# Routing of a row in one turn of the attention loop in place of two, with all its scatters in one turn

**Profile.** One profiled execution on the slowest core, in us unless ns is written; L12 is line 12 of the kernel. 1 busy time (PEld: TensorE's weight loads), 2 busy tenths in 40 slices (PEclk: granted clock), 3 DMA queues, 4 the chain that ended last, 5 costly groups with the idle time before them and its releaser, 6 DMA issues.

```text
span 809.3 us, 14480 instructions
## 1 busy us (share of the span) xinstructions
PE 647.5 (80%) x3986; PEld 425.6 (53%) x3986; DVE 490.7 (61%) x1402; ACT 431.6 (53%) x1284; POOL 335.7 (41%) x430
## 2 busy tenths in 40 slices
PE   4988899999999997820577576189999999987786
PEld 3867678878887785420233233135444444434554
DVE  5236557887788877440333333366777776658995
ACT  1444465456645664100233332248888888866786
POOL 6011013776777656556577776521221220001210
PEclk9999899999999999665678987559999999999998
DMA  9589000000000000010599997520101100000000
GB/s 303 173 259 360 9 8 16 16 15 29 15 15 15 23 22 16 15 39 1 145 237 245 248 242 155 142 79 27 53 28 52 52 0 0 1 1 14 26 32 33
DMA packets 48630, 63.98 MB, mean 79 GB/s; under 512 B 10257, under 2 KB 38225, under 8 KB 48465
## 3 DMA queue, kind: packets, MB, share of 16 engines
q1 hardware_dynamic: 38352, 54.02, 20.6%
q0 software_dynamic: 10240, 9.52, 7.0%
HBM read 45.86 MB, written 17.65 MB: 78 GB/s over the span
## 4 chain that ended last, share of the span: by engine, by line
PE 48%; issue 17%; ACT 11%; DMA 10%; DVE 7%; POOL 6%; DVEq 0%; POOLq 0%; ACTq 0%; SPq 0%
PE PS L439 8%; PE PS L450 6%; PE PS L487 5%; DMA XG<-routed,GI 5%; PE PS L673 4%; PE PS L475 4%; DMA summed<-OS,SI 4%; PE PS L668 4%; PE PS L652 3%; PE PS L465 3%; POOL slots L1558 2%; ACT WGU L1420 2%; ACT FA L1449 2%; PE PS L696 1%; PE PS L572 1%
## 5 line engine op out<-in xcount | busy, mean ns | idle before, releaser
L1558 POOL DMA_INDIRECT slots<-tok,where x128 | 128.8, 1006 | 48.0 <-issue 34.2
L1540 POOL TENSOR_TENSOR rstd<-veps,negroot 128x1 f32<-128x1 f32 x48 | 29.4, 612 | 238.5 <-DVE veps L1105 128.1
L1063 DVE TENSOR_REDUCE nm<-PS 128x8 f32<-128x1024 f32 x64 | 78.3, 1224 | 40.5 <-PE PS L652 40.4
L1438 ACT ACTIVATE P<-PS 128x512 f32<-128x512 f32 x128 | 75.0, 599 | 34.4 <-PE PS L673 33.1
L1323 ACT ACTIVATE P<-PS,nmx 128x128 f32<-128x128 f32 x256 | 90.1, 383 | 5.4 <-DVE nmx L895 5.0
L439 PE MATMUL PS<-xnT,NV 128*128 128x128 f32 x512 | 66.2, 292 | 7.4 <-ACT BD L1308 7.4
L439 PEld LDWEIGHTS PS<-xnT,NV 128*128 128x128 f32 x512 | 65.5, 208 | 9.2 <-ACT xnT L1304 8.6
L561 PE MATMUL PS<-CO,XG 128*128 128x128 f32 x64 | 17.0, 357 | 60.4 <-DMA XG<-routed,GI 60.4
L1621 POOL DMA_INDIRECT summed<-OS,SI x32 | 51.0, 1592 | 24.3 <-DVE OS L1030 9.4
L450 PE MATMUL PS<-BD,MID 128*128 128x256 f32 x256 | 60.2, 379 | 0.0
L487 PE MATMUL PS<-NV,MID 128*128 128x256 f32 x256 | 59.0, 384 | 0.0
(11 more groups left out here) (195 smaller groups left out, 1421.6 us busy)
## 6 DMA issues: line engine op xcount, KB each, us to landing
WGU<-wgu SPq DMA_DIRECT2D x32, 384.0 KB, 4.2
NV<-summed SPq DMA_DIRECT2D x32, 256.0 KB, 3.0
WD<-wd SPq DMA_DIRECT2D x32, 192.0 KB, 5.0
FA<-fold_a SPq DMA_DIRECT2D x8, 576.0 KB, 3.8
summed<-YS SPq DMA_DIRECT2D x1, 4224.0 KB
FB<-fold_b SPq DMA_DIRECT2D x8, 384.0 KB, 3.1
routed<-XR SPq DMA_DIRECT2D x16, 160.0 KB, 1.8
summed<-YS SPq DMA_DIRECT2D x1, 2176.0 KB
```

Of the source, the lines that this page charges most:

```text
L1063: nc.vector.tensor_reduce(nm[:, g * KV:g * KV + KV], PS[:, g % 2 * 2:g % 2 * 2 + 2, :].rearrange("p a (k t) -> p (a k) t", t=128), AX.X, A ...
L1438: nc.scalar.activation(PE1[:, kv, :], bank[4 + kv % 2], ACT.Exp, scale=SCALE1).then_inc(e_ready, 1)
L1558: nc.gpsimd.indirect_dma_start(slots, bass.IndirectOffsetOnAxis(ap=where[:, u, k:k + 1], axis=0), tok[:, u, :], None, bounds_check=E * CAP ...
```

**Timings so far.**

| what | us |
|---|---|
| median of three runs | 803.12 (801.89 to 805.41) |
| the profiled execution, own time | 811.15 |
| its span in the profile | 809.3 |
| TensorE busy in the span | 647.5 (80%) |
| VectorE busy | 490.7 (61%) |
| ScalarE busy | 431.6 (53%) |
| GpSimd busy | 335.7 (41%) |
| scatters (L1558), 128 of 1006 ns | 128.8 |

**Reference program.**

```python
x = x + _L0_xattn_ref(_layernorm(x), ctx, ...)      # 16 heads, 128 keys
x = x + _L0_ffn_ref(_layernorm(x), gate_w, ...)

logits = x @ gate_w.T                                # per token, 64 experts
probs = softmax(logits)
w, sel = top_k(probs, 8)
w = w / sum(w)
oh = one_hot(sel, 64)
pos = sum(cumsum(oh, axis=0) * oh, -1) - 1           # place of the token in its expert
valid = pos < 64                                     # capacity of an expert
...
xin = zeros(...).at[eid, slot].set(x[tok])
```

**Modification.** TensorE computes logits and places of row b-2 in the same turn: the transposes of the normalised row come after the first turned probabilities, the logits after the first scores, the places after the contexts. `project` waits for the places of the row before it, which are now counted in the same turn. VectorE normalises for the routing right after the first half of the probabilities, reads the logits and chooses ahead of the maxima, and reads places, weighs and writes indices at the end of its list. ScalarE computes the routing's exponentials ahead of those of the scores. GpSimd issues the eight scatters of row b-3 in one turn: four after the root for the routing, four at the end. The pipeline has one turn less behind the last row.

```diff
 # TensorE: project(b)
                 since(pe, x1_ready, b)
-                since(pe, place_read, b - 1)
+                since(pe, place_read, b)
 # TensorE: route_places(b, u)
                 pe.wait_ge(sel_ready, b + 1)
-                pe.wait_ge(x1_ready, min(b + 2, B) if isinstance(b, int) else b + 2)
+                pe.wait_ge(x1_ready, b + 1)
 # TensorE: attend(b, u)
-                ask, back, rows, route, place = turn_has(b, 1, -1, 2, -2, -3)
+                ask, back, rows, route = turn_has(b, 1, -1, 2, -2)
                 if ask:
                     queries(b + 1, 1 - u)
                 if back:
                     turn_probs(b - 1, 1 - u, 0, ask)
+                if route:
+                    route_rows(b - 2, u)
                 if ask:
                     scores(b + 1, 1 - u, 0)
+                if route:
+                    route_logits(b - 2)
                 if back:
                     turn_probs(b - 1, 1 - u, 1, ask)
-                if route:
-                    route_rows(b - 2, u)
                 if ask:
                     scores(b + 1, 1 - u, 1)
                 if back:
                     contexts(b - 1, 1 - u)
-                if place:
-                    route_places(b - 3, 1 - u)
                 if route:
-                    route_logits(b - 2)
+                    route_places(b - 2, u)
                 if rows:
                     turn_rows(b + 2, u)
                 if back:
                     project(b - 1)
...
-            for b in range(B - 2, B + 3):
+            for b in range(B - 2, B + 2):
 # VectorE: attend(b, u)
                 if cur:
                     normalise(b, u, 0)
+                if added:
+                    route_normed(b - 2, u)
                 if back:
                     probs_turned(b - 1, 0)
                 if first:
                     stats(b + 3, 1 - u)
-                if added:
-                    route_normed(b - 2, u)
                 if cur:
                     normalise(b, u, 1)
-                if rows:
-                    normed(b + 2, u)
                 if back:
                     probs_turned(b - 1, 1)
+                if added:
+                    read_logits(b - 2, u)
+                    choose(b - 2, u)
                 if ask:
                     maxima(b + 1, 1 - u, 0)
-                if place:
-                    read_places(b - 3, 1 - u)
-                if added:
-                    read_logits(b - 2, u)
+                if rows:
+                    normed(b + 2, u)
                 if ask:
                     maxima(b + 1, 1 - u, 1)
-                if place:
-                    weigh(b - 3, 1 - u)
-                    places(b - 3, 1 - u)
                 if added:
-                    choose(b - 2, u)
+                    read_places(b - 2, u)
+                    weigh(b - 2, u)
+                    places(b - 2, u)
 # ScalarE: attend(b, u)
                 if back:
                     contexts(b - 1)
+                if routed:
+                    route_exp(b - 2, u)
                 if ask:
                     exps(b + 1, 1 - u, 0)
                 if rows:
                     rows_turned(b + 2, u)
                 if ask:
                     exps(b + 1, 1 - u, 1)
-                if routed:
-                    route_exp(b - 2, u)
 # GpSimd: attend(b, u)
-                added, first, cur, placing, placed = turn_has(b, -2, 3, 0, -3, -4)
+                added, first, cur, placing = turn_has(b, -2, 3, 0, -3)
                 if added:
                     pool.wait_ge(var2_ready, b - 1)
                     nc.gpsimd.tensor_tensor(rstd[:, 2, :], veps[:, 2, :], negroot[:, :],
                                             ALU.pow).then_inc(rstd2_ready, 1)
+                if placing:
+                    scatter(b - 3, 1 - u, 0)
                 if first:
                     root(b + 3, 1 - u)
...
-                if placed:
-                    scatter(b - 4, u, 1)
                 if placing:
-                    scatter(b - 3, 1 - u, 0)
+                    scatter(b - 3, 1 - u, 1)
```

More of the change, by code:

```diff
@@ L951, in attend @@
             def attend(b, u):
-                added, cur, first, rows, back, ask, place = turn_has(b, -2, 0, 3, 2, -1, 1, -3)
+                added, cur, first, rows, back, ask = turn_has(b, -2, 0, 3, 2, -1, 1)
                 if added:
@@ L965, in attend @@
                     stats(b + 3, 1 - u)
-                if added:
-                    route_normed(b - 2, u)
                 if cur:
                     normalise(b, u, 1)
+                if back:
+                    probs_turned(b - 1, 1)
+                if added:
+                    read_logits(b - 2, u)
+                    choose(b - 2, u)
+                if ask:
+                    maxima(b + 1, 1 - u, 0)
                 if rows:
                     normed(b + 2, u)
[L972 to L975, removed]
-                if place:
-                    read_places(b - 3, 1 - u)
-                if added:
-                    read_logits(b - 2, u)
                 if ask:
                     maxima(b + 1, 1 - u, 1)
-                if place:
-                    weigh(b - 3, 1 - u)
-                    places(b - 3, 1 - u)
                 if added:
-                    choose(b - 2, u)
+                    read_places(b - 2, u)
+                    weigh(b - 2, u)
+                    places(b - 2, u)
             dve.wait_ge(ld_x, 16)
@@ L1005, in _ @@
                 ch.leave(B // 2 - 4)
-            for b in range(B - 4, B + 3):
+            for b in range(B - 4, B + 2):
                 attend(b, b % 2)
@@ L1595, in _ @@
                 ch.leave(B // 2 - 4)
-            for b in range(B - 4, B + 4):
+            for b in range(B - 4, B + 3):
                 attend(b, b % 2)
```

**After the run.** New time over old: 1.0081, so slower.

The changed kernel takes 813.13 us (median of 14 runs, 807.82 to 816.93), the kernel before 805.67 us in the runs beside it: a ratio of 1.0081, 95% interval 1.0053 to 1.0110. It is slower by 7.5 us.

A forecast was written before the change was run, and what follows sets the result against it. The prediction took TensorE as the limit in the first attention's loop and GpSimd's scatters behind the last row. Its terms, +18.2 - 9.4 = +8.8 us, gave 812 us; it forecast 811.5 us, range 803 to 818.

The forecast's parts named there:

- The loss per turn: First attention's loop: TensorE stands 1.4 us per turn waiting for places read behind the second maxima; turns 2 to 14, +18.2 us.
- That nothing gives the wait back: First attention's loop closes over project, addition, VectorE's list and project, so all 1.4 us per turn stay.
- The gain at the end: Behind the last row, GpSimd's scatters: row 14 begun 7.9 us earlier, 1.5 us more from turn 16; together -9.4 us.
- The strongest way to the other side: Loop: gaps and other waits cut the stall to 0.5 us per turn (+6.5); tail gives 11 us: 798.6 us; faster, 0.10.

**Why the prediction was right.**

**The outcome.** The change made the kernel 7.5 us slower (813.1 against 805.7 us, ratio 1.0081, interval 1.0053 to 1.0110); forecast were 8.4 us (811.5 against the 803.1 of the kernel before in three runs; the forecast's own sum gives 8.8, 811.9 us). The main cause is one wait. `project`, on TensorE, writes into the bank in which the places are counted, and waits until VectorE has read them; the change puts that reading behind the choice and both maxima, and TensorE stands 1.06 us in each turn. Shown: with the places counted into another bank, and every list in its new order, the kernel took 792.6 us, 0.9837 of the kernel before; with the two reading instructions moved ahead of the second maxima and nothing else, 796.3 us, 0.9881. The thirteen turns of the loop, 17.9 us longer with the change, came back by 17.1 and by 16.3 us.

**The loss per turn: right in size.** The prediction took the end of the second maxima from the trace before, put the 1.31 us of the choice ahead of it, let it fill VectorE's wait of 0.59 us, and got a reading at 248.88 where project had started at 247.48: 1.4 us per turn. Measured are 17.68 us against 16.35, 1.33 us, and 17.9 us over the thirteen turns where 18.2 were forecast. But part of that agreement is luck: 13 x 1.33 is 17.3, and one turn of 19.37 us, with the projection at a granted clock of 0.67, added 1.7 us, while the turns at the loop's end were a little shorter. The prediction had no term for the clock. It also called the places read in the same turn new; `project` waited for a reading in its own turn before as well, ahead of the second maxima (from 246.27 us on, with `project` at 247.48). What changed is what stands ahead of the reading in VectorE's list.

**That nothing gives the wait back: right, but over another path.** Reading the places behind the weighing lengthened TensorE's wait from 1.06 to 1.69 us and the turn from 17.68 to 18.31 us, the same 0.63. The prediction closed the loop over the projection, the addition and VectorE's list. In the changed kernel that path has slack: behind the addition VectorE waits 0.6 to 0.8 us and again 0.2 us in each turn for the turned probabilities. What closes is projection, next queries and turned probabilities on TensorE, then VectorE's list from there to the reading. The prediction had counted only the 0.59 us ahead of the reading as VectorE's slack; the waits for the turned probabilities (0.65 and 0.20 us in the turn that it read) were there before too. Since they stayed, leaving them out cost the sum nothing, and that is luck. Where VectorE was held up ahead of them (the scatters spread over two turns, the root late), these waits did take up part of the delay: a forecast of 20 us a turn that used the same path came out at 19.0.

**Why a wait at all for other columns.** The output of project and the places have different columns of one bank. The Trainium skill, page "PSUM — Partial Sum Buffer", section "PSUM bank collisions raise a hardware error", says that two engines must not be in the same bank and the same 32 partitions at once, whatever the columns, so semaphores have to guard by bank. By that rule the wait could not just be dropped, and the cure is another bank or an earlier reading. No run here lets the two collide; what the runs show is the price of the shared bank, 0.9837 without it, and with it 1.0081 or 0.9881 by the place of the reading.

**The gain at the end: right in kind, too small.** Forecast were 9.4 us: 7.9 because row 14's scatters start sooner behind the last addition, and 1.5 in the turn before it. Measured are 12.1 us: the scatters of row 14 begin 2.1 us behind the last addition where they began 10.0 us behind it, 7.8 us as forecast, and the turn before it is 0.9 us shorter. What the forecast had no term for lies one turn earlier still, 3.3 us between the additions of rows 13 and 14: 17.2 us before, at a granted clock of 0.70, and 13.9 after, at 0.88 (14.9 at 0.77 in a second profile, with 12.1 in the next turn where it was 14.2 before). With GpSimd's scatters regrouped on the kernel before, that turn took 13.1 us at 0.87; there, too, the root no longer stood behind scatters. How much of this is the root and how much the clock is not shown.

**What the two parts are worth.** All scatters of a row in one turn, with the routing still over two, left the kernel at 0.9982 (0.9947 to 1.0017) and shortened the end by 3.2 us: three rows of scatters still followed the last addition. The routing in one turn, with the scatters still over two, shortened the end by 7.7 us, but took 1.0274, more than the 1.0081 of both parts: the root for the routing stood 3.5 us behind its variance, VectorE waited up to 2.9 us a turn for it, and the thirteen turns took 247.1 us, not 230.6. Together they bring 12.1 us at the end, and the changed kernel spends these, and 5.8 us more, in the turns of the loop, nearly all of it through the wait of project.

**The strongest way to the other side: not seen.** It had TensorE's other waits absorb the stall down to 0.5 us a turn. They did not: the turn stayed 1.3 us longer, and when the wait was taken away the time did fall to 792.6 us, with all of the gain at the end kept.

**What to carry to other kernels.**

When a stage is moved forward by a turn, look for the buffer that it shares with work on the critical engine, and for the instruction on the other engine that releases it. Everything that stands ahead of that instruction in its engine's list, from the last wait on, comes into the loop if the critical engine waits for it. Count the list up to the release, and put it as early as its data allow; here two instructions of 0.2 us, moved ahead of two reductions of 1.28 us together, were worth 2% (0.9881 against 1.0081). And take an expected gain at the end of a pipeline apart from the loss per turn: both were real here, 12.1 and 17.9 us, and only the sum looked small. Before saying over which path a loop closes, look for idle time on it: a stretch in which the engine waits for somebody else is not on the path.

**What the runs showed of the hardware.**

The price of a short wait of TensorE was not linear in these runs. Without a wait ahead of the projection (the kernel before, and the changed one with the places in another bank) the granted clock was 1.00 in all thirteen turns. With a wait of 1.06 us ahead of it one turn of thirteen (two in a second profile) ran the 16 matmuls in 5.38 us and not 3.69; with 1.69 us it was nine of thirteen, at a granted clock of 0.68 over the projection, a mean between the two levels (1.2 and 2.4 GHz), where it was 1.00 over the ten microseconds ahead of it, the wait among them. The 0.63 us more of waiting cost 8 us by themselves and, in eight more turns with a slow projection, about 14 us through the clock, and the kernel went from 1.0081 to 1.0351. The Trainium skill, page "TensorE: Matmul & The Clock Gate", section "HAM oscillation — how this bites in real kernels", describes a kernel that waits for data in every iteration and so is throttled anew in each. The trace with the longer wait agrees for nine of the thirteen turns; the four others, with a wait as long, kept the full clock, and what sets them apart is not shown.
